# Moving about 160 of the 577 steps of the list that orders a two-layer cross-attention kernel

### What is the reference?

```python
# layer 0
q = hidden_states @ Wq
k_text = text @ Wk
v_text = text @ Wv
logits = jnp.einsum('bhqd,bhkd->bhqk', q_h, k_h) * scale
probs = jax.nn.softmax(logits, axis=-1)
text_out = jnp.einsum('bhqk,bhkd->bhqd', probs, v_h)
...
scores = jnp.einsum('bhqd,bhkd->bhqk', q_h, ip_k_h) * scale
text_probs = jax.nn.softmax(jnp.einsum('bqc,bkc->bqk', q, k_text) * scale, axis=-1)
q_sem = jnp.einsum('bqk,bkc->bqc', text_probs, text)
sem = jnp.einsum('bqc,bnc->bqn', q_sem, ip) * scale
fused = scores + SEM_SCALE * sem[:, None, :, :]
ip_probs = jax.nn.softmax(fused, axis=-1)
ip_probs = ip_probs * spatial_mask[None, None, :, None]
...
hs = text_out + IP_SCALE * ip_out
out = hs @ Wout + bout
out = out + residual
# layer 1
out_text = _sdpa(q, k, v)
out_ip = _merge_heads(_sdpa(q, k_ip, v_ip, mask=mask_ip))
out = out_text + IP_SCALE * out_ip
out = out @ w_out + b_out
out = out + residual
```

### What was edited?

The list has the same 577 steps; about 160 stand elsewhere, most by one to ten places. No code, shape, engine or buffer changes, but ring banks follow the order of the list. The stretches that hold the steps spoken of below:

```diff
...
-0.weight.3 0.q.0 0.k.0.2 0.masks.0 0.qs.0.1 0.weight.4 0.v.0.0 0.tp.0 0.mask.1 0.tpn.0 0.v.0.1 0.begin.v.0.2 0.tpT.0 0.max.0.0 0.max.0.1 0.qs.0.3
-0.v.0.2 0.sem.0 0.max.0.8 0.begin.v.0.3 0.load.13 0.semT.0 0.begin.k.1.0 0.ip.1 0.max.0.9 0.max.0.2 0.max.0.3 0.ks.0.2 0.begin.k.1.1 0.max.0.10
...
-0.max.0.15 0.exp.0.0.1 0.exp.0.0.2 0.v.1.2 0.exp.0.1.0 0.mT.0.1 0.exp.0.1.1 0.weight.7 0.wo.0 0.pv.0.0 0.exp.0.1.2 0.exp.0.2.0 0.ipk.1 0.exp.0.2.1
...
-2.gram.0 2.tpn.0 1.max.1.2 1.qs.1.0 1.max.1.10 2.tpT.0 2.begin.v.0.1 1.max.1.4 2.sem.0 1.max.1.6 1.qs.1.2 2.v.0.1 1.max.1.16 2.begin.v.0.2 1.max.1.18
-1.mT.1.0 1.max.1.12 2.v.0.2 1.max.1.14 2.begin.k.1.1 2.begin.k.1.0 1.mT.1.1 2.max.0.0 2.max.0.1 2.k.1.0 2.max.0.8 2.k.1.1 2.semT.0 2.max.0.9 2.max.0.2
...
-2.qs.0.2 1.exp.1.0.0 2.max.0.3 2.begin.v.0.3 1.exp.1.0.1 2.v.0.3 2.max.0.10 1.exp.1.0.2 2.max.0.11 2.max.0.4 1.exp.1.1.0 1.exp.1.1.1 2.max.0.5
-1.exp.1.1.2 1.pv.1.0 2.max.0.6 1.exp.1.2.0 1.qs.1.3 2.qs.0.3 1.exp.1.2.1 2.max.0.7 1.exp.1.2.2 2.max.0.16 2.ks.0.0 2.max.0.17 2.ks.0.3 1.exp.1.3.0
-1.pv.1.1 2.mT.0.0 2.ks.1.0 2.max.0.18 1.exp.1.3.1 2.max.0.19 1.exp.1.3.2 1.pv.1.2 2.max.0.12 1.exp.1.4.0 2.ks.1.3 2.max.0.13 1.exp.1.4.1 1.exp.1.4.2
...
-2.max.0.14 2.max.0.15 1.pv.1.3 2.ks.0.1 1.pv.1.4 2.mT.0.1 1.oT.1.0 2.masked 2.exp.0.0.0 2.ks.1.1 2.exp.0.0.1 2.exp.0.0.2 1.oT.1.1 2.v.1.0 2.exp.0.1.0
...
-3.ks.1.3 3.exp.0.2.1 3.exp.0.2.2 3.pv.0.1 3.ks.1.1 3.exp.0.3.0 3.exp.0.3.1 3.exp.0.3.2 3.kip 3.pv.0.2 3.exp.0.4.0 3.exp.0.4.1 3.exp.0.4.2 3.pv.0.3
-3.masked 2.exp.1.0.0 3.pv.0.4 3.ks.1.0 3.oT.0.0 3.oT.0.1 3.oT.0.2 2.fill.1.313 2.exp.1.0.1 3.begin.v.1.0 3.hsT.0 2.exp.1.0.2 3.out.0 2.exp.1.1.0
-2.exp.1.1.1 3.xT.1 3.q.1 3.extra 3.v.1.0 2.exp.1.1.2 3.begin.v.1.1 2.exp.1.2.0 2.pv.1.0 3.v.1.1 3.v.1.2 3.max.1.0 3.max.1.8 2.pv.1.1 3.ks.1.2
-3.max.1.2 2.exp.1.2.1 3.qs.1.0 3.qs.1.2 2.exp.1.2.2 3.max.1.10 2.exp.1.3.0 3.max.1.4 2.exp.1.3.1 3.max.1.6 2.exp.1.3.2 2.pv.1.2 3.mT.1.0 2.exp.1.4.0
...
+0.weight.3 0.q.0 0.ks.0.3 0.k.0.2 0.masks.0 0.ip.1 0.v.0.0 0.tp.0 0.mask.1 0.ks.0.2 0.tpn.0 0.v.0.1 0.weight.4 0.qs.0.3 0.tpT.0 0.begin.v.0.2
+0.max.0.0 0.v.0.2 0.max.0.1 0.sem.0 0.max.0.8 0.begin.v.0.3 0.semT.0 0.max.0.9 0.begin.k.1.0 0.load.13 0.weight.5 0.max.0.2 0.aux.1 0.max.0.3 0.aux.0
...
+0.max.0.15 0.exp.0.0.1 0.exp.0.0.2 0.v.1.2 0.wq.1 0.mT.0.1 1.next 0.weight.7 0.exp.0.1.0 0.exp.0.1.1 0.pv.0.0 0.exp.0.1.2 0.exp.0.2.0 0.ipk.1
+0.exp.0.2.1 0.exp.0.2.2 0.pv.0.1 0.exp.0.3.0 0.wo.0 0.ks.1.3 0.exp.0.3.1 0.exp.0.3.2 0.pv.0.2 0.exp.0.4.0 0.exp.0.4.1 0.kip 0.ks.1.1 0.masked 0.ks.1.2
...
+1.exp.0.4.2 0.out.1 1.pv.0.3 1.kip 1.qs.1.1 2.ks.0.1 0.store.1 1.pv.0.4 1.residual.0 1.oT.0.0 1.oT.0.1 1.oT.0.2 2.q.0 1.extra 1.hsT.0 1.v.1.2
...
+2.semT.0 1.exp.1.0.0 2.max.0.9 2.qs.0.2 2.ks.0.3 2.max.0.2 2.max.0.3 2.begin.v.0.3 2.max.0.10 1.exp.1.0.1 2.v.0.3 1.exp.1.0.2 1.exp.1.1.0 2.max.0.11
+3.next 2.max.0.4 2.max.0.5 1.exp.1.1.1 1.pv.1.0 1.exp.1.1.2 2.ks.0.2 1.exp.1.2.0 1.exp.1.2.1 2.max.0.6 2.max.0.7 2.max.0.16 1.exp.1.2.2 1.pv.1.1
+2.mT.0.0 2.max.0.17 1.exp.1.3.0 2.ks.1.1 1.exp.1.3.1 2.max.0.18 1.exp.1.3.2 2.max.0.19 2.max.0.12 1.pv.1.2 1.exp.1.4.0 1.exp.1.4.1 2.max.0.13
...
+3.masked 3.exp.0.1.2 3.pv.0.0 3.exp.0.2.0 3.exp.0.2.1 3.exp.0.2.2 3.pv.0.1 3.ks.0.3 3.ks.1.0 3.extra 3.exp.0.3.0 3.exp.0.3.1 3.kip 3.ks.1.1
+3.exp.0.3.2 3.pv.0.2 3.exp.0.4.0 3.exp.0.4.1 3.exp.0.4.2 3.pv.0.3 2.exp.1.0.0 3.pv.0.4 3.oT.0.0 2.exp.1.0.1 3.ks.1.2 3.oT.0.1 3.oT.0.2 2.fill.1.313
+3.begin.v.1.0 3.hsT.0 3.qs.1.3 2.exp.1.0.2 3.qs.1.0 2.exp.1.1.0 3.qs.1.2 3.out.0 2.exp.1.1.1 3.xT.1 2.exp.1.1.2 3.qs.1.1 3.q.1 2.exp.1.2.0 2.pv.1.0
+2.exp.1.2.1 3.v.1.0 3.begin.v.1.1 3.v.1.1 3.v.1.2 3.ks.1.3 3.max.1.0 3.max.1.8 2.pv.1.1 3.max.1.2 2.exp.1.2.2 3.max.1.10 2.exp.1.3.0 3.max.1.4
...
```

More of the change, by code:

```diff
@@ L51 @@
 ORDER = """
-0.warm.0 0.ctx.0.0 0.weight.0 0.qs.0.0 0.ctx.0.1 0.ks.0.0 0.ks.0.1 0.ctx.0.2 0.weight.1 0.ks.0.3 0.weight.2 0.kt.0 0.gram.0 0.k.0.0 0.k.0.1 0.qs.0.2
-0.weight.3 0.q.0 0.k.0.2 0.masks.0 0.qs.0.1 0.weight.4 0.v.0.0 0.tp.0 0.mask.1 0.tpn.0 0.v.0.1 0.begin.v.0.2 0.tpT.0 0.max.0.0 0.max.0.1 0.qs.0.3
-0.v.0.2 0.sem.0 0.max.0.8 0.begin.v.0.3 0.load.13 0.semT.0 0.begin.k.1.0 0.ip.1 0.max.0.9 0.max.0.2 0.max.0.3 0.ks.0.2 0.begin.k.1.1 0.max.0.10
-0.weight.5 0.max.0.11 0.v.0.3 0.max.0.4 0.max.0.5 0.k.1.0 0.aux.1 0.max.0.6 0.max.0.7 0.k.1.1 0.max.0.16 0.load.12 0.max.0.17 0.begin.v.1.0 0.max.0.18
@@ L56 @@
-0.aux.0 0.mT.0.0 0.weight.6 0.begin.v.1.1 0.max.0.19 0.load.14 0.load.15 0.max.0.12 1.next 0.max.0.13 0.v.1.0 0.max.0.14 0.ones.0 0.v.1.1 0.exp.0.0.0
-0.max.0.15 0.exp.0.0.1 0.exp.0.0.2 0.v.1.2 0.exp.0.1.0 0.mT.0.1 0.exp.0.1.1 0.weight.7 0.wo.0 0.pv.0.0 0.exp.0.1.2 0.exp.0.2.0 0.ipk.1 0.exp.0.2.1
-0.ks.1.3 0.ks.1.1 0.exp.0.2.2 0.kip 0.wq.1 0.pv.0.1 0.exp.0.3.0 0.exp.0.3.1 0.exp.0.3.2 0.pv.0.2 0.exp.0.4.0 0.exp.0.4.1 0.ks.1.2 0.exp.0.4.2 0.ipkT.1
-1.ctx.0.0 0.pv.0.3 0.pv.0.4 0.masked 0.oT.0.0 0.oT.0.1 0.ks.1.0 0.oT.0.2 1.ctx.0.1 1.kt.0 1.ctx.0.2 0.qs.1.3 0.residual.0 1.qs.0.0 0.ipv.1 0.hsT.0
@@ L60 @@
[L60 to L67, removed]
@@ L68 @@
-1.exp.0.4.0 1.exp.0.4.1 1.exp.0.4.2 2.qs.0.1 0.store.1 2.qs.0.0 0.out.1 1.pv.0.3 1.qs.1.1 1.pv.0.4 1.oT.0.0 1.oT.0.1 1.oT.0.2 1.residual.0 2.q.0
-1.hsT.0 1.v.1.2 2.ctx.0.0 2.ctx.0.1 1.out.0 2.ctx.0.2 2.kt.0 1.xT.1 2.k.0.0 1.q.1 2.k.0.1 3.next 2.k.0.2 2.ks.0.2 2.v.0.0 2.tp.0 1.max.1.0 1.max.1.8
-2.gram.0 2.tpn.0 1.max.1.2 1.qs.1.0 1.max.1.10 2.tpT.0 2.begin.v.0.1 1.max.1.4 2.sem.0 1.max.1.6 1.qs.1.2 2.v.0.1 1.max.1.16 2.begin.v.0.2 1.max.1.18
-1.mT.1.0 1.max.1.12 2.v.0.2 1.max.1.14 2.begin.k.1.1 2.begin.k.1.0 1.mT.1.1 2.max.0.0 2.max.0.1 2.k.1.0 2.max.0.8 2.k.1.1 2.semT.0 2.max.0.9 2.max.0.2
@@ L76 @@
[L76 to L83, removed]
@@ L88 @@
[L88 to L91, removed]
+0.ctx.0.0 0.qs.0.0 0.qs.0.2 0.qs.0.1 0.warm.0 0.ctx.0.1 0.weight.0 0.ctx.0.2 0.weight.1 0.kt.0 0.ks.0.0 0.gram.0 0.weight.2 0.k.0.0 0.ks.0.1 0.k.0.1
@@ new lines @@
+0.weight.3 0.q.0 0.ks.0.3 0.k.0.2 0.masks.0 0.ip.1 0.v.0.0 0.tp.0 0.mask.1 0.ks.0.2 0.tpn.0 0.v.0.1 0.weight.4 0.qs.0.3 0.tpT.0 0.begin.v.0.2
+0.max.0.0 0.v.0.2 0.max.0.1 0.sem.0 0.max.0.8 0.begin.v.0.3 0.semT.0 0.max.0.9 0.begin.k.1.0 0.load.13 0.weight.5 0.max.0.2 0.aux.1 0.max.0.3 0.aux.0
+0.begin.k.1.1 0.max.0.10 0.max.0.11 0.v.0.3 0.max.0.4 0.max.0.5 0.max.0.6 0.max.0.7 0.k.1.0 0.max.0.16 0.load.12 0.max.0.17 0.k.1.1 0.begin.v.1.0
+0.max.0.18 0.mT.0.0 0.max.0.19 0.begin.v.1.1 0.max.0.12 0.weight.6 0.max.0.13 0.load.14 0.v.1.0 0.load.15 0.max.0.14 0.v.1.1 0.ones.0 0.exp.0.0.0
@@ new lines @@
+0.max.0.15 0.exp.0.0.1 0.exp.0.0.2 0.v.1.2 0.wq.1 0.mT.0.1 1.next 0.weight.7 0.exp.0.1.0 0.exp.0.1.1 0.pv.0.0 0.exp.0.1.2 0.exp.0.2.0 0.ipk.1
+0.exp.0.2.1 0.exp.0.2.2 0.pv.0.1 0.exp.0.3.0 0.wo.0 0.ks.1.3 0.exp.0.3.1 0.exp.0.3.2 0.pv.0.2 0.exp.0.4.0 0.exp.0.4.1 0.kip 0.ks.1.1 0.masked 0.ks.1.2
+0.exp.0.4.2 0.ipkT.1 0.pv.0.3 1.ctx.0.0 0.qs.1.3 1.ctx.0.1 0.residual.0 0.pv.0.4 0.oT.0.0 0.oT.0.1 1.kt.0 0.oT.0.2 1.ctx.0.2 0.ipv.1 0.extra 0.ks.1.0
+0.hsT.0 1.v.0.0 0.out.0 1.q.0 0.xT.1 1.k.0.0 0.q.1 1.k.0.1 1.k.0.2 1.v.0.1 1.tp.0 1.qs.0.0 1.tpn.0 0.max.1.0 0.max.1.8 1.qs.0.1 0.qs.1.0 1.begin.v.0.2
@@ new lines @@
+1.gram.0 0.max.1.2 0.max.1.10 1.v.0.2 1.tpT.0 0.max.1.4 1.begin.v.0.3 0.qs.1.2 0.max.1.6 1.v.0.3 0.max.1.16 1.sem.0 0.mT.1.0 0.max.1.18 0.qs.1.1
+1.qs.0.3 1.begin.k.1.0 0.max.1.12 0.max.1.14 1.qs.0.2 1.k.1.0 1.begin.k.1.1 0.exp.1.0.0 0.mT.1.1 1.max.0.0 1.max.0.1 1.k.1.1 1.max.0.8 0.exp.1.0.1
+1.max.0.9 1.max.0.2 0.exp.1.0.2 0.exp.1.1.0 1.ks.0.1 0.exp.1.1.1 0.exp.1.1.2 1.max.0.3 0.pv.1.0 1.max.0.10 1.max.0.11 0.exp.1.2.0 2.next 0.exp.1.2.1
+1.max.0.4 0.exp.1.2.2 1.max.0.5 0.pv.1.1 1.max.0.6 0.exp.1.3.0 1.max.0.7 1.max.0.16 0.pv.1.2 1.ks.0.3 1.mT.0.0 1.max.0.17 1.ks.1.1 0.exp.1.3.1
@@ new lines @@
+0.exp.1.3.2 1.max.0.18 1.semT.0 1.max.0.19 1.max.0.12 0.exp.1.4.0 0.exp.1.4.1 1.ks.1.2 1.max.0.13 0.exp.1.4.2 1.max.0.14 0.pv.1.3 0.pv.1.4 1.max.0.15
+1.exp.0.0.0 1.exp.0.0.1 1.ks.0.0 1.exp.0.0.2 1.v.1.0 1.mT.0.1 1.exp.0.1.0 1.exp.0.1.1 1.exp.0.1.2 0.oT.1.0 0.oT.1.1 0.oT.1.2 1.ks.1.3 1.exp.0.2.0
+1.pv.0.0 1.pv.0.1 1.ks.0.2 1.exp.0.2.1 1.exp.0.2.2 1.begin.v.1.1 0.hsT.1 1.exp.0.3.0 1.v.1.1 1.exp.0.3.1 1.exp.0.3.2 1.exp.0.4.0 1.pv.0.2 1.exp.0.4.1
+1.exp.0.4.2 0.out.1 1.pv.0.3 1.kip 1.qs.1.1 2.ks.0.1 0.store.1 1.pv.0.4 1.residual.0 1.oT.0.0 1.oT.0.1 1.oT.0.2 2.q.0 1.extra 1.hsT.0 1.v.1.2
@@ new lines @@
+2.ctx.0.0 2.ctx.0.1 1.out.0 1.ks.1.0 2.ctx.0.2 1.qs.1.3 2.qs.0.3 2.kt.0 1.xT.1 2.k.0.0 1.q.1 2.k.0.1 2.k.0.2 2.v.0.0 2.tp.0 2.qs.0.1 1.max.1.0
+1.max.1.8 2.tpn.0 2.gram.0 1.masked 1.max.1.2 1.max.1.10 2.tpT.0 2.qs.0.0 2.begin.v.0.1 1.max.1.4 2.sem.0 1.max.1.6 2.v.0.1 1.max.1.16 2.begin.v.0.2
+1.max.1.18 1.qs.1.0 1.qs.1.2 2.v.0.2 1.mT.1.0 1.max.1.12 1.max.1.14 2.begin.k.1.1 2.begin.k.1.0 1.mT.1.1 2.max.0.0 2.max.0.1 2.k.1.0 2.max.0.8 2.k.1.1
+2.semT.0 1.exp.1.0.0 2.max.0.9 2.qs.0.2 2.ks.0.3 2.max.0.2 2.max.0.3 2.begin.v.0.3 2.max.0.10 1.exp.1.0.1 2.v.0.3 1.exp.1.0.2 1.exp.1.1.0 2.max.0.11
@@ new lines @@
```

(8 more changed lines are left out.)

7 lines of the change are left out of this document (added).

### What does the profiler show before the change?

How to read it: one execution, slowest core, us unless ns; L and a number is a source line. 1 busy time by engine, 2 the same in 40 slices (tenths; PEclk the granted TensorE clock), 3 DMA queues, 4 the chain that set the end, 5 groups by cost and what they waited for, 6 DMA issues and landing times.

```text
span 288.4 us, 7296 instructions; the slowest of 8 cores (285.6 to 288.4 us)
## 1 busy us (share of the span) xinstructions
PE 275.2 (95%) x2858; PEld 244.0 (85%) x2858; DVE 185.5 (64%) x573; ACT 137.7 (48%) x311; POOL 60.6 (21%) x109
## 2 busy tenths in 40 slices
...
GB/s 169 292 270 157 219 121 55 172 166 212 144 162 163 44 11 181 130 76 178 133 177 49 43 33 133 69 45 88 162 191 3 2 4 85 128 135 3 4 2 40
DMA packets 22052, 32.10 MB, mean 111 GB/s; under 512 B 5596, under 2 KB 17338, under 8 KB 22011
## 3 DMA queue, kind: packets, MB, share of 16 engines
...
## 4 chain that ended last, share of the span: by engine, by line
PE 78%; ACT 7%; DMA 7%; DVE 5%; issue 2%; POOL 0%; SPq 0%; DVEq 0%; ACTq 0%; POOLq 0%
PE ring_banks L1016 41%; PE outputs_pair L1169 10%; PE ring_banks L1130 8%; PE ring_banks L1146 8%; PE ring_banks L1026 6%; DMA prob<-in_w_v_ip_dram 4%; ACT prob L609 3%; DMA prob<-in_w_k_text_dram 3%; PE outputs_pair L1130 2%; PE ring_banks L1278 2%; DVE prob L819 1%; DVE k_lo L772 1%; PE ring_banks L1260 1%; ACT w_hi L538 1%; DMA q_st<-q_lo 1%
## 5 line engine op out<-in xcount | busy, mean ns | idle before, releaser
L1016 PE MATMUL ring_banks<-w_hi,ctx_hi 128*125 128x320 f32 (+1 forms) x128 | 41.8, 326 | 2.7 <-DVE w_lo L724 1.3
L1146 PE MATMUL ring_banks<-q_st,k_st 103*125 103x224 f32 x240 | 40.7, 286 | 0.3 <-DVE k_lo L772 0.2
L1130 PE MATMUL ring_banks<-k_st,q_st 96*112 96x376 f32 (+1 forms) x130 | 37.5, 357 | 2.3 <-issue 1.5
L1016 PE MATMUL ring_banks<-w_lo,ctx_hi 128*125 128x320 f32 (+1 forms) x128 | 39.6, 309 | 0.0
L1016 PE MATMUL ring_banks<-w_hi,ctx_lo 128*125 128x320 f32 (+1 forms) x128 | 39.5, 309 | 0.0
L1169 PE MATMUL outputs_pair<-prob,val 125*17 125x112 f32 x1280 | 37.3, 260 | 1.3 <-ACT prob L609 1.0
L819 DVE TENSOR_TENSOR prob<-ring_banks,semT 125x448 f32<-125x448 f32 x60 | 34.1, 617 | 6.5 <-PE ring_banks L1146 5.9
L1146 PEld LDWEIGHTS ring_banks<-q_st,k_st 103*125 103x125 f32 x240 | 33.9, 188 | 4.7 <-issue 3.1
L609 ACT ACTIVATE prob<-prob 125x448 f32<-125x448 f32 x60 | 32.5, 578 | 10.7 <-DVE prob L819 10.6
L807 DVE CUSTOM_DVE_ANT_0 ring_banks<-ring_banks,sem_f 112x298 f32<-112x298 f32 x80 | 37.3, 466 | 0.0
L615 ACT ACTIVATE prob<-ring_banks 125x448 f32<-125x448 f32 x60 | 29.7, 545 | 13.0 <-PE ring_banks L1146 9.9
...
## 6 DMA issues: line engine op xcount, KB each, us to landing
...
```

The costliest lines, as they stand in the source:

```text
L1016: last = nc.tensor.matmul(dst, *terms[t], start=(t == 0), stop=(t == n - 1))
L1130: last = nc.tensor.matmul(t[0:S, 0:TP], q_st[place][0:rows, p, r * S:r * S + S], k_st[place][0:rows, p, :], start=True, stop=True)
L1146: last = nc.tensor.matmul(t[0:CT, r * PAIR_W:r * PAIR_W + PAIR_W], k_st[place][0:K_EXP, p, c * CT:c * CT + CT], q_st[place][0:K_EXP, p, :] ...
```

### How fast was the old version?

| | |
|---|---|
| time, median of 3 runs | 290.36 us (290.29 to 290.69) |
| the profiled execution | 290.2 us, span 288.4 us on the slowest core |
| spans of the 8 cores | 285.6 to 288.4 us |
| granted TensorE clock | 1.000 on all cores |
| TensorE matmul | 275.2 us busy (95%), 2858 matmuls |
| VectorE | 185.5 us busy (64%) |
| ScalarE | 137.7 us busy (48%) |
| GpSimd | 60.6 us busy (21%) |
| DMA | 32.10 MB, mean 111 GB/s |

### What was predicted before the run?

The prediction took TensorE to bound the kernel, busy 275.2 of 288.4 us. It summed 290.4 - 0.4 (start) - 0.4 (last batch) = 289.6 us, 8 times in 10 between 288.7 and 290.8.

### Faster or slower?

About level: a run takes 0.43% less time than it did.

| | before | after |
|---|---|---|
| time, median of 22 runs each | 290.71 us (289.35 to 294.85) | 289.69 us (287.82 to 291.88) |
| ratio, 95% interval | | 0.9957 [0.9938, 0.9977] |
| profiled execution, its span | 290.2, 288.4 us | 288.34, 286.5 us |
| spans of the 8 cores | 285.6 to 288.4 us | 284.1 to 286.5 us |
| mean of the 8 spans | 287.03 us | 285.43 us |

The account below looks back on a forecast made before the run.

Parts of the forecast that it names:

- Step 1: From 66 to 205 us: moves there gain almost nothing, as TensorE idles only 0.84 of its 13.2 us there.
- Step 2: Start: weight 7 goes ahead of the exponentials on ScalarE, weight 4 behind the text softmax; a gain of 0.4 us.
- Step 3: Last batch: an exponent step fills the hole before q.1, 0.3 us; key transfer after query transfers, 0.1 us.
- The other side: Batches 2 and 3: maxima may wait 1.65 us in all for reordered transfers, giving 291.2 us; slower had chance 0.21.

### Why was the prediction right in its sum and wrong in where it lay?

The forecast was 289.6 us, from 290.4 by 0.4 us at the start and 0.4 us in the last batch, and faster as the likeliest. Measured were 289.69 us against 290.71, a ratio of 0.9957 [0.9938, 0.9977]. The time and its side were right; two gains were sized too low, one of them was placed at the wrong mechanism, and one gain and one loss were not seen. That the time came so near is partly luck: the stretches gained 1.6 us where 0.8 were counted, but the kernel before took 290.71 us over 22 runs and not 290.4, and the slowest core, which makes the time, gained less than the mean one.

**The main cause.** TensorE bounds the kernel, and the new list takes waits away from in front of its steps: behind the first matmul, 9.00 us of waits in the mean of the 8 cores became 7.38 us, and the mean span of a core went from 287.03 to 285.43 us. TensorE's work is unchanged (275.4 us busy in both means). The two differences agree in part by chance, as 0.46 us of the waits were only covered by filler matmuls (below). By TensorE's starts of the same steps it is -0.63 us at the start (46 to 73 us), -0.70 from layer 1's first query projection to batch 1's first output (74 to 130 us), +0.37 from 190 to 228 us, and -0.60 in the last batch. Most of these waits are of one kind: TensorE stood for a PSUM bank, for data or for a landing that an engine or queue off the critical path had in hand, and that one got there later because something else stood ahead of it in the one list.

**Step 1, moves between 66 and 205 us gain almost nothing: wrong.** The argument was that TensorE idles only 0.84 of 139 us there. Those rows were of one core, the slowest, and said little of the others: 0.53 of its 0.84 us stood before layer 1's third query projection at 195 us, where fillers now cover the wait and nothing is gained, and only 0.13 before the maxima step 0.max.1.2 at 86 us. In the mean of the 8 cores that wait was 0.30 us, on single ones up to 0.59. It fell to nothing, and the stretch up to it went from 12.31 to 11.88 us, the length that before's two quickest cores had already (11.87). It waited for stacked queries to land. In the four kernels in which VectorE normalizes the text softmax ahead of layer 1's first maximum they landed 11.56 to 11.91 us after the projection, in the six others 12.16 to 12.39, though their transfer was issued at the same 9.17 us; the ten kernels part by that order without overlap, but by what way it acts is not shown. With that normalization first and the start's order, but without the swaps at 84 us, the stretch took 12.17 us. The rest came only with three moves at once: the value step ahead of the Gram step, that normalization first, and the transpose of its result behind the value step, since the list's order also gives out the banks. The value step moved alone, ahead of the Gram step (beside the last batch's moves, which have their effect 160 us later) waited 1.13 us for a bank, the stretch grew to 13.57 us, and the kernel took 293.26 us, 1.0074 [1.0047, 1.0100] of before. With the normalization moved too it still waited 0.45 us. A rival, that traffic of SyncE's queue delays the queries, fell: with that queue freed 0.62 us earlier alone the wait was 0.29 us. The three moves together without the rest of the change were not run, so this piece is shown by its failed parts and by the full kernel, not alone. The 0.27 us from there to batch 1's first output (43.38 to 43.11 us) are for the most part no gain of the order there: the kernel with the value step moved alone has before's order in this stretch and took 43.14 us, and of before's own cores the quickest took 43.11 and the slowest 44.03, with a wait of 0.59 us before one exponent step. A rival for it is the number of switches between matmuls of plain fp32 and of fp32r, two fewer in the new order. An exponent step does mostly take 0.22 us between two fp32r neighbours, 0.31 with one plain neighbour and up to 0.39 with two, which at 0.09 us a switch would make 0.18 us; but the quickest cores of before and after (43.11 and 43.06) are only 0.05 us apart.

**Step 2, the start: right mechanism, sized at 0.4, measured 0.63 us.** Weight 7's casts on ScalarE ahead of exponentials instead of between them: moved alone they shortened the stretch of the first outputs from 4.04 to 3.70 us, 0.34 us, and the wait before the second product with the values (0.27 us) was gone. Weight 4, named beside it, showed nothing: up to the first exponent scores both kernels need 45.8 us, though traces with the same order there differ by up to 0.6 us, so that a small effect would not be seen. What was missed is that VectorE ends batch 0's maxima sooner and frees the bank that the last value projection waits for; the order of the start alone, with weight 7 where it was, brought that stretch from 1.95 to 1.65 us (this run also had the text softmax's normalization moved, 35 us later).

**Step 3, the last batch: sized at 0.4, measured 0.60 us, wrong mechanism.** 0.3 us were expected from an exponent step that fills the hole before q.1. That hole did shrink (0.53 to 0.30 us), but the stretch from the last head transpose to q.1 stayed at 4.60 and 4.59 us: idle time moved to the transpose ahead of q.1 (0.22 to 0.44 us). The prediction's own sentence, that the chain keeps its length, says why: a hole ahead of a step that a chain holds is not a gain, unless the work put in it would else have come behind the chain and delayed something. What gained was behind q.1: up to layer 1's first maxima the stretch went from 8.96 to 8.56 us, because a value step no longer gets a bank that ScalarE has yet to empty (the wait fell from 0.46 to 0.06 us), and because the queries land in time for it more often. Most of it comes with the engines' order: moved alone it brought the whole last batch from 43.69 to 43.35 us, the transfers' order alone to 43.65 (then TensorE still waits 0.47 us for the bank), both together to 43.09. How the last 0.26 us divide is open, since the queries' landing alone moves the mean of a trace by some 0.2 us (43.69 to 43.85 in four kernels with the old order there), and in ten timed runs each neither half could be told from no change. The 0.1 us counted for the transfers lies within that spread. The remaining 0.2 us of the 0.60 lie behind the first maxima; 0.16 of them came with the engines' order alone.

**The other side, 291.2 us, did not come.** It had the key transfer that goes last delay the first maxima of batch 2, and a query transfer the maxima of batch 3, for 1.65 us. There is no wait before either in the trace. A loss came from elsewhere: from 190 to 228 us the new order is 0.37 us longer. With the old order put back there that stretch took 32.49 us against 32.83 in after and 32.46 in before; the whole kernel, at 0.9948 [0.9912, 0.9984] of before, is too close to after's 0.9957 to show it in the time. The loss has two parts. On four of the 8 cores of after the first maxima of batch 2's layer 1 came 0.4 us later, because a query transfer landed late, of which 0.2 were left at its last maxima, 0.10 us in the mean; the same happened on four cores of a kernel with the old order there, so this need not be the order. On every core the steps between the last maxima of batch 2's layer 1 and batch 3's exponent scores took 13.25 us instead of 13.02, with a wait of 0.13 us for VectorE. The fillers (matmuls on constants), which run in the new order ahead of the third query projection and are missing ahead of a transpose, neither gain nor lose: with or without them TensorE came to both steps at the same time on the cores without the late landing (66.71 and 19.5 us for the stretches up to them). Which of the moves costs the 0.23 us was not run.

**Time and rows.** The mean core gained 1.60 us, 0.56%, the time 0.43%. The time is that of the slowest of 8 cores, and in 5 of after's 22 runs that core had spent a short while at half clock (below); the median of the runs in which no core did is 289.17 us.
